# Decoder layer on eight cores: attention scores in four row groups at once, split operands two deep, a new order of the work

### What does this kernel compute?

```
x = x + attn(_layernorm(x))                       (W_attn, causal, T5 relative bias, softmax, W_proj)
x = x + xattn(_layernorm(x), ctx, ctx, mask)      (Wq, Wk, Wv, Wo, padding mask, softmax)
x = x + ffn(_layernorm(x))

attn:   att = q k^T / sqrt(16) + rel_bias ; causal ; softmax ; att v ; @ W_proj + b_proj
xattn:  scores = q k^T / sqrt(16) ; where(mask == 0, -1e9) ; softmax ; probs v ; @ Wo.T
ffn:    silu(fp4_linear(x, w_gate)) * fp4_linear(x, w_up) -> fp4_linear(h, w_down)
fp4_linear: both operands are quantised to FP4 in blocks of 16 and multiplied back by their scales
```

### Which lines change?

Score matmuls now go to all four row groups in turn, each into a bank of its own. The four `score` banks serve the row maxima and the transposed scores alternately, in the order of the list `SCORES`. Operands that were held once (`xnT`, `ctxT`, `khl`, `qm`, `vaug`, `mT`, `att`, `attT`, `xqT` and the small statistics) are held twice. The products with the leading part come first in each group, then those with the remainder; the values are two pieces of work, one with the leading and one with the remaining part of the probabilities; `down` begins on the leading parts. The projections and the gate and up products wait for the release of their whole split source (`taken`) ahead of their first product. The steps and the fixed lag of the stages are gone, and the list of every engine is in a new order.

```diff
-SLOTS = 2 * NB
-BEHIND = 2
-STAGES = "LABCDE"
+QUAD = range(NB)
...
+USES = ("L.xnT.0.0 L.v.0.1 L.q.0.0 L.k.0.1 L.xnT.1.0 A.ctxT.0.0 L.mT.0.1 L.q.1.0 L.v.1.1 L.k.1.1 B.k.0.0 L.xnT.2.1 "
...
+SCORES = ("M.L.0 T.A.0 M.L.1 T.A.1 M.L.2 T.A.2 M.B.0 T.B.0 M.L.3 T.A.3 M.B.1 T.B.1 M.L.4 T.A.4 M.B.2 T.B.2 M.L.5 T.A.5 "
+          "M.B.3 T.B.3 M.L.6 M.B.4 T.B.4 T.A.6 M.L.7 T.A.7 M.B.5 T.B.5 M.B.6 T.B.6 M.B.7 T.B.7").split()
...
-        xnT = {s: sb(f"xnT_{s}", [P, 2, KT, P], F16) for s in "AB"}
-        ctxT = sb("ctxT", [P, 2, KT, P], F16)
-        khl = {s: sb(f"khl_{s}", [P, 2, 2, P], F16) for s in "AB"}
...
+        xnT = {s: [sb(f"xnT_{s}{n}", [P, 2, KT, P], F16) for n in range(2)] for s in "AB"}
+        ctxT = [sb(f"ctxT{n}", [P, 2, KT, P], F16) for n in range(2)]
+        khl = {s: [sb(f"khl_{s}{n}", [P, 2, 2, P], F16) for n in range(2)] for s in "AB"}
+        qm = {s: [sb(f"qm_{s}{n}", [P, 2, 2, 2, P], F16) for n in range(2)] for s in "AB"}
+        vaug = {s: [sb(f"vaug_{s}{n}", [P, 2, H, VW], F16) for n in range(2)] for s in "AB"}
...
-        scores = stack.enter_context(nc.psum_tensor("score", [P, 2 * 512], F32))
-        score = [scores[:, n * 512:(n + 1) * 512] for n in range(2)]
-        scoreT = [pb("scoreT0"), pb("scoreT1")]
+        scores = stack.enter_context(nc.psum_tensor("score", [P, NB * 512], F32))
+        score = [scores[:, p * 512:(p + 1) * 512] for p in QUAD]
...
-            def exps(t, s, p):
-                k, u = units_before(t, s, p), UNITS.index((s, p))
-                act.wait_ge(sem("scoreT_full"), k + 1)
-                if k >= 4:
-                    act.wait_ge(sem("probs_lo"), k - 3)
+            def exps(b, s, p):
+                k = units_before(b, s, p)
+                act.wait_ge(sem("scoreT_full"), k // NB + 1)
+                if k >= NB:
+                    act.wait_ge(sem("probs_lo"), k - NB + 1)
+                nc.scalar.activation(probs[:, p, :], score[p], ACT.Exp).then_inc(sem("probs"), 1)
...
+            def feature_major(b, s, what, w0, src, source):
+
+                bank, full = opened(b, (s, what))
+                w = split[OF[s], "qk"]
+                if s == "L":
+                    for c in range(2):
+                        nc.tensor.matmul(bank[:, c * P:(c + 1) * P], bqk[:, w0 + c * P:w0 + (c + 1) * P], minus16[:, :],
+                                         start=(c == 0), stop=False)
+                taken(b, source)
                 for c in range(2):
-                    cols = slice(w0 + c * P, w0 + (c + 1) * P)
-                    if s == "L":
-                        nc.tensor.matmul(bank[:, c * P:(c + 1) * P], bqk[:, cols], minus16[:, :], start=True, stop=False)
                     for k in range(KT):
-                        for wx, sx in PRODUCTS:
-                            last = nc.tensor.matmul(bank[:, c * P:(c + 1) * P], split[OF[s], "qk"][:, wx, k, cols],
-                                                    src[:, sx, k, :], start=(s != "L" and k == 0 and wx + sx == 0),
-                                                    stop=(k == KT - 1 and (wx, sx) == PRODUCTS[-1]))
+                        for wx in range(2):
+                            nc.tensor.matmul(bank[:, c * P:(c + 1) * P], w[:, wx, k, w0 + c * P:w0 + (c + 1) * P],
+                                             src[:, 0, k, :], start=(s != "L" and c + k + wx == 0), stop=False)
+                taken(b, source)
+                for c in range(2):
+                    for k in range(KT):
+                        last = nc.tensor.matmul(bank[:, c * P:(c + 1) * P], w[:, 0, k, w0 + c * P:w0 + (c + 1) * P],
+                                                src[:, 1, k, :], start=False, stop=(c == 1 and k == KT - 1))
                 last.then_inc(full, 1)
 
-            def token_major(t, use, w, src, bias=None):
-                bank, full = opened(t, use)
+            def token_major(b, use, w, src, source, bias=None):
+                bank, full = opened(b, use)
                 if bias is not None:
                     for x in range(2):
                         nc.tensor.matmul(bank[:, 0:D], ident16[:, :], bias[:, x, :], start=(x == 0), stop=False)
+                taken(b, source)
                 for k in range(KT):
-                    for wx, sx in PRODUCTS:
-                        last = nc.tensor.matmul(bank[:, 0:D], src[:, sx, k, :], w[:, wx, k, :],
-                                                start=(bias is None and k == 0 and wx + sx == 0),
-                                                stop=(k == KT - 1 and (wx, sx) == PRODUCTS[-1]))
+                    for wx in range(2):
+                        nc.tensor.matmul(bank[:, 0:D], src[:, 0, k, :], w[:, wx, k, :],
+                                         start=(bias is None and k + wx == 0), stop=False)
...
+            def score_bank_free(kind, s, b, p):
+
+                place = SCORE.index((kind, s, b))
+                if place == 0:
+                    return
+                last_kind, last_s, last_b = SCORE[place - 1]
+                if last_kind == "M":
+                    pe.wait_ge(sem("score_free"), 2 * maxima_before(last_b, last_s) + p // 2 + 1)
+                else:
+                    pe.wait_ge(sem("probs"), units_before(last_b, last_s, p) + 1)
+
...
-            def maximum_scores(t, s, pair):
+            def maximum_scores(b, s):
 
                 for h in range(HB):
                     c, e = h // 2, h % 2
-                    for p in pair:
+                    for p in QUAD:
                         rows = slice(32 * p, 32 * p + 32)
-                        last = nc.tensor.matmul(score[p % 2][:, h * P:(h + 1) * P], qm[OF[s]][rows, e, 0, c, :],
-                                                khl[OF[s]][rows, 0, c, :], start=False, stop=(h == HB - 1))
-                        if h == HB - 1:
-                            last.then_inc(sem("score_full"), 1)
...
+                        last = nc.tensor.matmul(score[p][:, h * P:(h + 1) * P], qm[OF[s]][b % 2][rows, e, 0, c, :],
+                                                khl[OF[s]][b % 2][rows, 0, c, :], start=False, stop=(h == HB - 1))
+                last.then_inc(sem("score_full"), 1)
...
-            def transposed_scores(t, s, pair):
+            def transposed_scores(b, s):
 
                 for h in range(HB):
-                    for p in pair:
+                    for p in QUAD:
                         rows = slice(32 * p, 32 * p + 32)
-                        nc.tensor.matmul(scoreT[p % 2][:, h * P:(h + 1) * P], row[rows, h, :], mT[s][rows, :],
+                        nc.tensor.matmul(score[p][:, h * P:(h + 1) * P], row[rows, h, :], mT[s][b % 2][rows, :],
                                          start=False, stop=False)
-                for c in range(2):
-                    for kp, qp in PRODUCTS:
-                        for p in pair:
+                for kp, qp in PRODUCTS:
+                    if qp:
+                        taken(b, ({"A": "L", "B": "B"}[s], "q"))
+                    if kp:
+                        taken(b, ({"A": "L", "B": "B"}[s], "k"))
+                    for c in range(2):
+                        for p in QUAD:
                             rows = slice(32 * p, 32 * p + 32)
-                            done = c == 1 and (kp, qp) == PRODUCTS[-1]
-                            last = nc.tensor.matmul(scoreT[p % 2][:, 2 * c * P:2 * (c + 1) * P], khl[s][rows, kp, c, :],
-                                                    qm[s][rows, :, qp, c, :], start=False, stop=done)
-                            if done:
-                                last.then_inc(sem("scoreT_full"), 1)
-
-            def probs_times_v(t, s, p):
-
-                u = UNITS.index((s, p))
-                pe.wait_ge(sem("probs_lo"), units_before(t, s, p) + 1)
-                if p == 0 and pv_used(t, s):
-                    pe.wait_ge(sem("pv_free"), pv_used(t, s))
+                            last = nc.tensor.matmul(score[p][:, 2 * c * P:2 * (c + 1) * P], khl[s][b % 2][rows, kp, c, :],
+                                                    qm[s][b % 2][rows, :, qp, c, :], start=False,
+                                                    stop=(c == 1 and (kp, qp) == PRODUCTS[-1]))
+                last.then_inc(sem("scoreT_full"), 1)
+
+            def probs_times_v(b, s, p):
+                pe.wait_ge(sem("probs_hi"), units_before(b, s, p) + 1)
+                if p == 0 and pv_used(b, s):
+                    pe.wait_ge(sem("pv_free"), pv_used(b, s))
                 for h in range(HB):
                     head = HB * p + h
-                    for px, vx in PRODUCTS:
-                        pr = (probs_hi, probs_lo)[px]
-                        last = nc.tensor.matmul(pv[:, head * VW:(head + 1) * VW], pr[:, u % 4, h * P:(h + 1) * P],
-                                                vaug[s][:, vx, head, :], start=(px + vx == 0),
-                                                stop=((px, vx) == PRODUCTS[-1]))
```

(421 more changed lines are left out.)

2668 lines of the change are left out of this document (1098 added, 1570 removed), and 24 rows, old and new, of the table USES.

### Where does the old version spend its time?

The page is one execution under the profiler, slowest core; times in us unless marked ns, Lnnn a source line. Parts: engine busy times, 40 slices in busy tenths (PEclk is TensorE's granted clock), DMA queues, the critical chain, the costliest instruction groups (busy, mean ns, idle before and its releaser), DMA issues.

```text
span 290.3 us, 7792 instructions; the slowest of 8 cores (284.7 to 290.3 us)
## 1 busy us (share of the span) xinstructions
PE 248.5 (86%) x3082; PEld 166.4 (57%) x3082; DVE 212.7 (73%) x455; ACT 185.5 (64%) x404; POOL 171.8 (59%) x232
## 2 busy tenths in 40 slices
PE   0694797878999999999999999999999979748775
PEld 0572384565678667666766676667667645324343
DVE  2697999967778568878966885687689478384571
ACT  3878664885887876688767767777385935433310
POOL 5506539487665835869289569558766775924100
PEclk9999559979999999999999999999999999795755
DMA  4799200000000000000000000000000000000000
GB/s 113 214 284 298 96 3 0 1 2 2 0 2 2 2 5 2 2 0 2 2 23 2 2 0 20 1 2 20 3 2 2 18 2 0 23 0 18 0 18 18
DMA packets 8633, 8.79 MB, mean 30 GB/s; under 512 B 979, under 2 KB 7700, under 8 KB 8598
## 3 DMA queue, kind: packets, MB, share of 16 engines
q1 hardware_dynamic: 8598, 8.30, 9.9%
HBM read 7.25 MB, written 1.05 MB: 29 GB/s over the span
## 4 chain that ended last, share of the span: by engine, by line
PE 61%; DVE 9%; POOL 7%; ACT 6%; SPq 6%; DMA 5%; issue 4%; POOLq 0%; ACTq 0%; DVEq 0%
PE gu L2025 7%; PE scoreT L1988 6%; PE work L1923 6%; PE work L1935 6%; PE pv L2003 5%; PE work L2044 5%; DMA ctxt<-ctx 5%; PE score L1948 4%; PE work L1911 4%; PE scoreT L1981 3%; POOL probs_lo L463 2%; PE score L1957 2%; PE scoreT L1973 2%; PE scoreT L1970 2%; PE scoreT L1971 2%
## 5 line engine op out<-in xcount | busy, mean ns | idle before, releaser
L463 POOL TENSOR_TENSOR probs_lo<-probs,probs_hi 128x512 f16<-128x512 f32 x64 | 76.7, 1209 | 35.3 <-ACT probs_hi L786 35.0
L779 ACT ACTIVATE probs<-scoreT 128x512 f32<-128x512 f32 x64 | 36.5, 594 | 16.2 <-PE scoreT L1988 16.0
L786 ACT ACTIVATE probs_hi<-probs 128x512 f16<-128x512 f32 x64 | 39.1, 630 | 0.4
L2044 PE MATMUL work<-wd,hqT 128*128 128x256 f16 (+1 forms) x144 | 22.7, 318 | 8.1 <-DVE hqT L1368 8.1
L2025 PE MATMUL gu<-wgu,xqT 128*128 128x512 f16 (+1 forms) x114 | 27.1, 375 | 1.0 <-DVE xqT L1368 0.9
L2044 PEld LDWEIGHTS work<-wd,hqT 128*128 128x128 f16 (+1 forms) x144 | 14.8, 110 | 14.7 <-issue 5.8
L1404 DVE TENSOR_REDUCE negmax_A<-score 128x8 bf16<-128x1024 f32 x16 | 19.5, 1219 | 2.6 <-PE score L1957 2.3
L1404 DVE TENSOR_REDUCE negmax_B<-score 128x8 bf16<-128x1024 f32 x16 | 19.5, 1220 | 1.7 <-PE score L1957 1.5
L1923 PE MATMUL work<-xnT_A,split_qk_A 128*128 128x128 f16 x192 | 16.8, 243 | 0.0
L426 POOL TENSOR_TENSOR mlp<-mlp 128x704 f32<-128x704 f32 x7 | 11.7, 1670 | 8.3 <-ACT mlp L723 8.3
L2025 PEld LDWEIGHTS gu<-wgu,xqT 128*128 128x128 f16 x114 | 10.6, 100 | 10.4 <-DVE xqT L1368 1.2
(11 more groups left out here) (256 smaller groups left out, 714.7 us busy)
## 6 DMA issues: line engine op xcount, KB each, us to landing
out<-outt SPq DMA_DIRECT2D x8, 128.0 KB, 1.7
ctxt<-ctx SPq DMA_DIRECT2D x1, 896.0 KB, 13.7
xt<-x SPq DMA_DIRECT2D x1, 768.0 KB, 8.8
mlp<-w_down SPq DMA_DIRECT2D x1, 704.0 KB, 9.3
mlp<-w_gate SPq DMA_DIRECT2D x1, 640.0 KB, 8.9
mlp<-w_up SPq DMA_DIRECT2D x1, 640.0 KB, 9.7
raw_qk_A<-wqk_a SPq DMA_DIRECT2D x1, 512.0 KB, 5.8
raw_qk_B<-wqk_b SPq DMA_DIRECT2D x1, 512.0 KB, 10.3
```

Of the source, the lines that this page charges most:

```text
L463: nc.gpsimd.tensor_tensor(probs_lo[:, u % 4, :], probs[:, u % 4, :], probs_hi[:, u % 4, :], ALU.subtract).then_inc(sem("probs_lo"), 1)
L779: nc.scalar.activation(probs[:, u % 4, :], scoreT[u % 2][:, :], ACT.Exp).then_inc(sem("probs"), 1)
L786: nc.scalar.activation(probs_hi[:, u % 4, :], probs[:, u % 4, :], ACT.Copy).then_inc(sem("probs_hi"), 1)
L2044: last = nc.tensor.matmul(bank[:, 0:D], hqT[0:w, sx, k, :], wd[0:w, wx, k, :], start=(k == 0 and wx + sx == 0), stop=(k == FT - 1 and (wx, ...
```

### How long did it take before?

| | us |
|---|---|
| median of 3 runs | 292.07 (289.48 to 293.28) |
| profiled execution, span of the slowest core | 290.3 (cores 284.7 to 290.3) |
| PE busy (TensorE) | 248.5 (86%) |
| DVE busy (VectorE) | 212.7 (73%) |
| ACT busy (ScalarE) | 185.5 (64%) |
| POOL busy (GpSimd) | 171.8 (59%) |

### Did it help?

Faster: a run takes 3.2% less time than it did.

The changed kernel takes 282.0 us (281.87 to 283.27, 4 runs) against 291.97 us (289.48 to 293.28, 4 runs) of the kernel before. The ratio is 0.968, with a 95% interval of 0.962 to 0.974: 10 us, or 3.2%, faster.

The account below looks back on a forecast made before the run. The prediction took TensorE to set the pace in the middle of the run (39.05 of 40 us busy from 100 to 140 us), with VectorE next. Its terms summed as 292 - 9 - 5 + 2 = 280 us, range 269 to 290.

Parts of the forecast that it names:

- the overlap of the row groups: Score matmuls on TensorE: four row groups overlap as two do, taking 9 us off the span.
- the new order, the second copies and the early values: Waits at the start and around the softmax: some of them go, estimated at 5 us less.
- the shared banks: Maxima and transposed scores taking turns in the same four banks: little slack in sixteen turns, charged 2 us more.
- Twelve 32x256 matmuls take 0.75 us, and four row groups halve this: 12 us.: TensorE's 32 groups of twelve 32x256 matmuls, 24 us in all: halved if four row groups overlap as two do.
- The 32x128 groups are already short; nothing for them.: TensorE's 32x128 matmuls, eight in 0.23 us or 29 ns each: already short, no gain counted.
- Three quarters of the groups lie where TensorE is full, so 9 us come off the span.: Share of the 12 us saved on 32x256 matmuls that shortens the span: about three quarters, 9 us.
- The wait for the whole split operand is what the kernel before does too; it only withholds a gain.: Projections and gate and up products waiting for their whole source: no cost against the kernel before.
- The tail stays as it is.: The end of the run: no change, nothing counted.
- The strongest way to the other side: Fixed engine lists meet shared banks and late projection starts badly: TensorE idles 16 us more, 296 us; no separate chance given.

### Why was the prediction right, and where its terms were wrong?

The forecast was 280 us in a range of 269 to 290, faster by over 2% with 0.72; measured were 282.0 us, from 291.97. The direction and the total held, the total by luck. The terms did not hold. The prediction had 9 us less for the overlap of the row groups, 5 us less for the new order, the second copies and the early values, and 2 us more for the shared banks. The runs give 16 to 23 us less for the overlap, and 6 to 13 us more for all the rest together.

**The main cause is the overlap of the four row groups on TensorE.** With the two halves of the scores parted by a full-width matmul the changed kernel took 312.7 us. With that matmul at the same late place but ahead of both halves it took 289.5 us. The difference is 23.2 us; on a core of each with nearly the same clock (0.926 and 0.925) it is 304.8 less 284.0, 20.8 us, for 22.7 us of TensorE's work (251.5 less 228.8). The change itself removed 20.2 us of that work on the slowest cores (248.5 to 228.3), and 17.2 us at nearly the same clock (245.5 to 228.3). If the span follows as it did there, by 20.8 for 22.7, these 17.2 us are worth 16 us, as an estimate.

**"Twelve 32x256 matmuls take 0.75 us, and four row groups halve this: 12 us."** Right. Twenty-four now take 0.76 us, and there were 32 groups of twelve.

**"The 32x128 groups are already short; nothing for them."** Wrong, a term put at nothing: 29 ns each did not mean that they couldn't overlap further. Sixteen now take the 0.23 us that eight took (120.70 to 120.93 us after the change). For the subtraction of the maxima that is 0.23 us in 16 places, 3.7 us. Ahead of full-width work, eight row-maximum matmuls took 0.33 us (145.34 to 145.67 us before the change) and sixteen take 0.33 us (138.29 to 138.62 us in the kernel with the late opening), 5.3 us. With the 12 us this makes 21 us. TensorE's busy time fell by 20.2 us on the slowest cores and by 17.2 us at nearly the same clock; where the difference to 21 went is not traced.

**"Three quarters of the groups lie where TensorE is full, so 9 us come off the span."** The reasoning held and the share was too careful: with the overlap taken away, 20.8 us of span came for 22.7 us of added work, over nine tenths.

**"The new order, the second copies and the early values take out 5 us."** Wrong, the wrong sign for the sum of all that is not overlap. The overlap alone would have gained about 16 us and the change gained 9.3 us at nearly the same clock, so the rest costs 6 to 7 us, by difference (13 us if one takes the 23.2 us and the 10 us of the medians). TensorE's idle time says the same: at nearly the same clock it rose from 43.8 to 51.7 us by the change, and with the overlap taken away again it was 53.3 us, against 55.2 us with the same late opening and the overlap kept. So taking the overlap away gave back only 1.9 us of idle time, and most of the new idle time comes with the rest of the change and not with TensorE being faster. Most of it lies between 60 and 220 us, where it grew from 4.4 to 15.6 us, split over some twenty kinds of wait, none over 1.8 us. Which part of the rest makes it is open: four row groups in the old order, or the new order without the shared banks, was not run. The early values, undone by placing them beside their remainder, moved the time from 282.0 to 283.9 us, within the spread. Left in their new places but waiting for the remainder they took the kernel to 307.4 us, so the new order depends on the early start. At the start the step was right in part: over the first 60 us TensorE's idle time fell from 20.3 to 18.7 us.

**"Turns in the same four banks: 2 us."** Open. TensorE's waits for a score bank from 60 to 220 us were 1.7 us before the change and are 2.5 us after it, so little of the new idle time is a wait for a bank itself. Opening two of the four banks later, right at their matmuls, cost 7.5 us by the medians and 4 us at nearly the same clock (280.0 and 284.0 us), so it matters where the bank turns stand in the list. The Trainium skill, "TensorEngine Tiling (Array Packing)", section "Gotcha 1: PSUM Pressure", says that row tiling raises the pressure on PSUM, since different row tiles write to different banks. The trace agrees in small: the maxima and the transposed scores had two banks each and now take turns in the same four, and the waits for a bank are the 0.8 us longer just given.

**"The wait for the whole split operand is what the kernel before does too; it only withholds a gain."** Right, and its size is now known: waiting for the leading part alone took the changed kernel to 279.1 us, 2.9 us less, though the intervals of the two ratios touch (0.958, from 0.950 to 0.965, and 0.968, from 0.962 to 0.974). TensorE's busy time from 60 to 220 us rose by 2.3 us with it, a fifth of the 11 us of new idle time there.

**"The tail stays as it is."** Right only if one counts from a fixed time: 17 us of TensorE's time after 220 us are idle before and after. Counted from the last exponential, the tail grew from 44.3 to 49.3 us, and TensorE's idle time in it from 14.2 to 16.5 us, since attention is done earlier and more is left behind it.

**"The strongest way to the other side: fixed lists meet the shared banks at the wrong moments, TensorE idles 1 us more per turn, 16 us in all, 296 us."** This came true by about half: TensorE's idle time grew by 9.9 us on the slowest cores (41.8 to 51.7), 0.6 us for each of the sixteen turns. The time stayed low because the overlap was worth more than the 9 us that were counted for it.

So the total came out near because two errors cancelled: the overlap was worth about twice the 9 us that were counted, and the rest was counted as a gain of 3 us and costs 6 us or more.

### What carries over to other kernels?

Where a TensorE at 97% runs matmuls over 32 rows in pairs of row groups, put all four row groups side by side, the short matmuls too, and keep full-width matmuls (the opening of a bank, above all) out from between them; within such a stretch the order of the row groups matters little. Here sixteen 32x128 matmuls came to take the 0.23 us of eight, and issuing them pair by pair instead of in turn moved the time by no more than 2.2 us (284.2 against 282.0). Price the saved engine time in full, and price the new order of the work on its own. Here it, the shared banks and the other parts of the change brought back most of the lost half as many short waits: TensorE's idle time hardly fell when the overlap was taken away (55.2 to 53.3 us). An undoing edit has to be checked in the trace before its time is read: issuing the scores pair by pair left the overlap in place (TensorE busy for 230.0 us against 228.3) and would have named the wrong cause. And compare cores at the same granted clock: between the slowest cores the change seemed to remove 20.2 us of TensorE's work, at nearly the same clock 17.2 us.
